# A message-passing kernel of four graph layers: edge arrays loaded in transfers of 96 and 15 rows, and layer 1's node stage rewritten

**Trace summary.** One profiled execution on the slowest core, in us unless ns is written; L12 is line 12 of the kernel. 1 busy time (PEld: TensorE's weight loads), 2 busy tenths in 40 slices (PEclk: granted clock), 3 DMA queues, 4 the chain that ended last, 5 costly groups with the idle time before them and its releaser, 6 DMA issues. The chain is left out here.

```text
span 5723.2 us, 77123 instructions
## 1 busy us (share of the span) xinstructions
PE 4340.5 (76%) x14421; PEld 2704.4 (47%) x14421; DVE 3967.4 (69%) x13233; ACT 2521.1 (44%) x7575; POOL 3345.5 (58%) x3571
## 2 busy tenths in 40 slices
PE   5677888878899997888888656666666467777774
PEld 3355666665444443333333334444444345555553
DVE  5566666666322225666666678888888789999998
ACT  3366666777222220000000245555554477766663
POOL 3677776760000005777777667777776477777772
PEclk9799999999999997656665677877788777777776
DMA  7899787876444443333333234444443355555553
GB/s 242 325 325 279 220 261 230 259 244 195 128 147 147 147 147 117 106 105 106 105 106 105 81 87 113 113 112 113 112 113 91 111 161 161 162 159 158 161 161 111
DMA packets 537854, 904.76 MB, mean 158 GB/s; under 512 B 74646, under 2 KB 397047, under 8 KB 532290
## 3 DMA queue, kind: packets, MB, share of 16 engines
q0 software_dynamic: 162608, 464.27, 27.4%
q1 hardware_dynamic: 374802, 435.88, 24.9%
HBM read 594.94 MB, written 308.81 MB: 158 GB/s over the span
## 5 line engine op out<-in xcount | busy, mean ns | idle before, releaser
L1637 POOL DMA_INDIRECT a_rows<-head_table,a_index x1664 | 1583.6, 952 | 537.2 <-issue 370.3
L1263 POOL DMA_INDIRECT e_rows<-msg_table,e_index x832 | 786.8, 946 | 1165.8 <-DVE e_index L1274 930.6
L1961 PE MATMUL a_psum<-a_rows,a_S 128*128 128x272 f32 (+1 forms) x3328 | 1214.1, 525 | 70.0 <-DVE agg L1856 68.9
L1324 PE MATMUL e_psum<-e_rows,e_S 128*128 128x256 f32 x1664 | 870.0, 640 | 184.9 <-DMA e_rows<-msg_table,e_index 121.6
L1227 POOL DMA_INDIRECT sorted<-e_sent,e_index x832 | 806.5, 969 | 333.4 <-issue 192.1
L1961 PEld LDWEIGHTS a_psum<-a_rows,a_S 128*128 128x128 f32 x3328 | 821.0, 263 | 287.4 <-DVE agg L1856 117.7
L1856 DVE TENSOR_TENSOR agg<-agg,a_psum 128x128 f32 (+2 forms) x3328 | 812.1, 284 | 79.5 <-PE a_psum L1961 61.7
L1324 PEld LDWEIGHTS e_psum<-e_rows,e_S 128*128 128x128 f32 x1664 | 388.3, 285 | 666.7 <-DMA e_rows<-msg_table,e_index 279.1
L1052 DVE TENSOR_TENSOR x<-x,e_pred 128x256 f32 x1072 | 451.1, 421 | 344.2 <-PE e_pred L1172 192.4
L742 PE MATMUL n_pm<-agg,n_hT 128*128 128x512 f32 x1568 | 686.6, 596 | 0.0
L1172 PE MATMUL e_pred<-e_back,e_S 128*128 128x256 f32 x2144 | 566.8, 403 | 63.5 <-DVE x L1052 36.7
(11 more groups left out here) (309 smaller groups left out, 5885.7 us busy)
## 6 DMA issues: line engine op xcount, KB each, us to landing
e_back<-sorted SPq DMA_DIRECT2D x268, 520.0 KB, 5.3
msg_table<-n_msg SPq DMA_DIRECT2D x49, 2048.0 KB, 7.5
a_loc_row<-loc_step SPq DMA_DIRECT2D x104, 512.0 KB
e_loc_row<-loc_half SPq DMA_DIRECT2D x104, 256.0 KB
a_rows<-head_table,a_index POOLq DMA_INDIRECT x1664
sorted<-e_back SPq DMA_DIRECT2D x24, 1040.0 KB
sorted<-zero SPq DMA_DIRECT2D x24, 1040.0 KB
sorted<-s_zeros POOLq DMA_DIRECT2D x16, 1040.0 KB
```

The source lines that it names most:

```text
L1263: nc.gpsimd.indirect_dma_start(rows[:, u, g, :], None, t["msg_table"][:, :], bass.IndirectOffsetOnAxis(ap=index[:, u, g:g + 1], axis=0)).t ...
L1324: last = nc.tensor.matmul(p_sum[g // 2][:, g % 2, :], S[:, u % 2, g, :], rows[:, u, g, :], start=True, stop=True)
L1637: nc.gpsimd.indirect_dma_start(rows[:, u, g, 0:F + H], None, t["head_table"][:, :], bass.IndirectOffsetOnAxis(ap=index[:, u, g:g + 1], axi ...
L1961: nc.tensor.matmul(p_sum[g % 4][:, 0:WL], S[:, u, g, :], rows[:, u, g, 0:WL], start=True, stop=True).then_inc(s["sum_done"], 1)
```

**Old kernel.**

| what | value |
|---|---|
| time, median of 3 | 5738.57 us (5736.27 to 5743.45) |
| the profiled execution: its own time, its span | 5724.9 us, 5723.2 us |
| TensorE, VectorE, ScalarE, GpSimd busy | 76%, 69%, 44%, 58% of the span |
| TensorE busy, granted clock, 1600 to 2000 us (node stage) | 100 of every 100 us, 1.00 |
| VectorE, ScalarE, GpSimd busy, 1600 to 1700 us | 22.34, 26.84, 0 us |
| TensorE busy and its clock, 1450 to 1475 us | 5.41 of 25 us, 0.52 |
| DMA share, 1300 to 1350, 1350 to 1400, 1400 to 1450 us (layer 0's last quads) | 0.73, 0.66, 0.53 |

**Reference program.**

```python
h = jnp.maximum(_layernorm(x, axis=-1), 0.0)
x = x + L0(h, weight, bias, src, dst, edge_weight)      # segment_sum(vals * (h @ weight)[src])
h = jnp.maximum(_layernorm(x, axis=-1), 0.0)
all_msg = jnp.einsum('nf,rfo->rno', h, weight)           # 16 products of 256x256 per node
msg = all_msg[rel_type, src] * norm
all_gate = jnp.einsum('nf,rf->rn', h, gate_weight[..., 0])
gate = jax.nn.sigmoid(all_gate[rel_type, src])[:, None]
x = x + jax.nn.relu(jax.ops.segment_sum(msg * gate, dst, num_segments=n_nodes))
...                                                      # two attention layers follow
```

**Change tried.** Each edge array's 111 full rows are loaded as 96 and 15 rows instead of in one transfer. Layer 1's node stage gets a function of its own. Its gate is no longer a matrix product: VectorE multiplies the normalized tile by gate weights that lie on every partition, a quarter of the relations at a time, and sums each relation's 256 products. The products go through 6 banks instead of 4, and VectorE empties 2 of 8 pairs, ScalarE 6. Statistics of 10 tiles are taken ahead of the first product, the others between the first tiles' work. The weights are loaded in 9 transfers among the loads of layer 0's last quads.

```diff
+    EVEN = FULL // 16 * 16
...
-                    sp.dma_start(raw[0:FULL, k, :], a[0:FULL * BP * P].rearrange("(p j) -> p j", p=FULL)).then_inc(loaded[k], 16)
+                    for lo, hi in ((0, EVEN), (EVEN, FULL)):
+                        sp.dma_start(raw[lo:hi, k, :], a[lo * BP * P:hi * BP * P].rearrange("(p j) -> p j", p=hi - lo)).then_inc(loaded[k], 16)
                     sp.dma_start(raw[FULL:NBP, k, 0:REST], a[FULL * BP * P:E].unsqueeze(0)).then_inc(loaded[k], 16)
...
-                    sp.wait_ge(loaded[k], 32)
+                    sp.wait_ge(loaded[k], 48)
...
+def message_weights(t):
+    flat_agg = t["agg"][:, :, :].rearrange("p t f -> p (t f)")
+    w = flat_agg[:, 0:2 * R * F].rearrange("p (c o) -> p c o", c=2)
+    gate_w = flat_agg[:, 2 * R * F:3 * R * F].rearrange("p (r f) -> p r f", f=F)
+    return w, gate_w
+def load_message_weights(sp, nc, t, ins, part):
+    w, gate_w = message_weights(t)
+    if part < 8:
+        c, r = part % 2, part // 2 * 4
+        sp.dma_start(w[:, c, r * F:(r + 4) * F].rearrange("p (r o) -> p r o", r=4),
+                     ins["L1_gnn_weight"][r:r + 4, c * P:(c + 1) * P, :].rearrange("r p o -> p r o")).then_inc(t["w1_in"], 16)
+    else:
+        with nc.allow_non_contiguous_dma(reason="gate weights, one column"):
+            sp.dma_start(gate_w.rearrange("p r f -> p (r f)"), ins["L1_gnn_gate_weight"].rearrange("r f a -> (r f a)").partition_broadcast(P)).then_inc(t["w1_in"], 16)
+def message_nodes(nc, t, ins):
+    PAIRS, BANKS, QUARTER = R // 2, 6, R // 4
+    CHUNKS = (slice(0, 10), slice(10, NT))
+    MORE = 6
+    BY_DVE = (2, 6)
+    BY_ACT = tuple(p for p in range(PAIRS) if p not in BY_DVE)
+    w, gate_w = message_weights(t)
     ctx = ExitStack()
     with ctx:
         def sb(n, shape, dt=F32):
+            return ctx.enter_context(nc.sbuf_tensor("n1_" + n, shape, dt))
+        def bank(n):
+            return ctx.enter_context(nc.psum_tensor("n1_" + n, [P, 512], F32))
+        sem = ctx.enter_context(semaphores(nc, "n1_"))
         def both(n):
             return [sem(n + "0"), sem(n + "1")]
         stats = sb("stats", [P, NT, 6])
         mean, diff, var, std = (sb(n, [P, NT]) for n in ("mean", "diff", "var", "std"))
+        rstd, shift, eps = sb("rstd", [P, NT]), sb("shift", [P, NT]), sb("eps", [P, 1])
+        h, hT = sb("h", [P, 3, F]), sb("hT", [P, 2, 2, P])
+        part, total, gate = sb("part", [P, 2, QUARTER, F]), sb("total", [P, 2, R]), sb("gate", [P, 2, R])
+        msg = sb("msg", [P, 2, R, F])
+        pT, pm = [bank(f"pT{i}") for i in range(2)], [bank(f"pm{i}") for i in range(BANKS)]
+        names = ["chain", "eps_set", "stat_done", "var_ready", "std_ready", "scale_ready", "normed", "turned", "copied", "filled",
+                 "by_act", "by_dve", "multiplied", "totalled", "gated"]
+        s = {n: sem(n) for n in names}
+        stored = both("stored")
+        table_rows = t["msg_table"].rearrange("(r t p) f -> t p r f", r=R, p=P)
+        def wait_emptied(pe, m):
+            if m < 0:
+                return
+            i, p = divmod(m, PAIRS)
+            if p in BY_DVE:
+                pe.wait_ge(s["by_dve"], i * len(BY_DVE) + BY_DVE.index(p) + 1)
+            else:
+                pe.wait_ge(s["by_act"], i * len(BY_ACT) + BY_ACT.index(p) + 1)
         with nc.Block() as block:
             @block.sync
             def _(sp):
+                for i in range(NT):
+                    sp.wait_ge(s["by_act"], (i + 1) * len(BY_ACT))
+                    sp.wait_ge(s["by_dve"], (i + 1) * len(BY_DVE))
+                    sp.dma_start(table_rows[i], msg[:, i % 2, :, :]).then_inc(stored[i % 2], 16)
+                for k in range(2):
+                    sp.wait_ge(stored[k], 16 * ((NT - k + 1) // 2))
+            @block.vector
+            def _(dve):
+                link = Chain(dve, s["chain"])
+                def bn(i):
+                    nc.vector.bn_stats(stats[:, i, :], t["x"][:, i, :]).then_inc(s["stat_done"], 1)
+                def variance(c):
...
+                def scales(c):
...
+                def gates(i, q):
+                    if i >= NT:
+                        return
+                    n = 4 * i + q
+                    if q == 0:
+                        dve.wait_ge(s["normed"], i + 1)
+                        freed(dve, s["gated"], i - 1)
+                    rels = slice(q * QUARTER, (q + 1) * QUARTER)
+                    freed(dve, s["totalled"], n - 1)
+                    nc.vector.tensor_tensor(part[:, n % 2, :, :], h[:, i % 3, :].unsqueeze(1).to_broadcast([P, QUARTER, F]),
+                                            gate_w[:, rels, :], ALU.mult).then_inc(s["multiplied"], 1)
+                    dve.wait_ge(s["multiplied"], n + 1)
+                    nc.vector.reduce_sum(total[:, i % 2, rels], part[:, n % 2, :, :], AX.X).then_inc(s["totalled"], 1)
+                def copy(i):
+                    if i >= NT:
+                        return
+                    freed(dve, s["filled"], (i - 1) * PAIRS)
+                    dve.wait_ge(s["turned"], i + 1)
+                    nc.vector.tensor_copy(hT[:, i % 2, :, :].rearrange("p c n -> p (c n)"), pT[i % 2][:, 0:F]).then_inc(s["copied"], 1)
+                def take(i, p):
+                    m = i * PAIRS + p
+                    dve.wait_ge(s["filled"], m + 1)
+                    dve.wait_ge(s["gated"], i + 1)
+                    freed(dve, stored[i % 2], 16 * (i // 2))
+                    nc.vector.tensor_tensor(msg[:, i % 2, 2 * p:2 * p + 2, :], pm[m % BANKS][:, :].rearrange("p (r f) -> p r f", r=2),
+                                            gate[:, i % 2, 2 * p:2 * p + 2].unsqueeze(2).to_broadcast([P, 2, F]), ALU.mult).then_inc(s["by_dve"], 1)
+                nc.vector.memset(eps[:, :], 1e-5).then_inc(s["eps_set"], 1)
+                first = CHUNKS[0].stop
+                for i in range(first):
+                    bn(i)
+                variance(0)
+                scales(0)
+                dve.wait_ge(t["w1_in"], 9 * 16)
+                copy(0)
+                for q in range(4):
+                    gates(0, q)
+                for i in range(NT):
+                    gates(i + 1, 0)
+                    gates(i + 1, 1)
+                    take(i, 2)
+                    for k in range(first + i * MORE, min(NT, first + (i + 1) * MORE)):
+                        bn(k)
+                    if i == (NT - first + MORE - 1) // MORE:
+                        variance(1)
+                    gates(i + 1, 2)
+                    copy(i + 1)
+                    gates(i + 1, 3)
+                    if i == (NT - first + MORE - 1) // MORE:
+                        scales(1)
+                    take(i, 6)
             @block.scalar
             def _(act):
+                def deviation(c):
+                    some = CHUNKS[c]
+                    act.wait_ge(s["var_ready"], c + 1)
+                    nc.scalar.activation(std[:, some], var[:, some], ACT.Sqrt, bias=eps[:, 0:1]).then_inc(s["std_ready"], 1)
+                def norm(i):
+                    if i >= NT:
                         return
+                    act.wait_ge(s["scale_ready"], 1 if i < CHUNKS[0].stop else 2)
+                    freed(act, s["turned"], i - 2)
+                    freed(act, s["totalled"], 4 * (i - 2))
+                    nc.scalar.activation(h[:, i % 3, :], t["x"][:, i, :], ACT.Relu, bias=shift[:, i:i + 1], scale=rstd[:, i:i + 1]).then_inc(s["normed"], 1)
+                def take(i, p):
+                    m = i * PAIRS + p
+                    act.wait_ge(s["filled"], m + 1)
+                    freed(act, stored[i % 2], 16 * (i // 2))
+                    for r in (2 * p, 2 * p + 1):
+                        last = nc.scalar.activation(msg[:, i % 2, r, :], pm[m % BANKS][:, r % 2 * F:(r % 2 + 1) * F], ACT.Copy,
+                                                    scale=gate[:, i % 2, r:r + 1])
+                    last.then_inc(s["by_act"], 1)
+                act.wait_ge(s["eps_set"], 1)
+                deviation(0)
+                norm(0)
+                norm(1)
+                for i in range(NT):
+                    act.wait_ge(s["totalled"], 4 * (i + 1))
+                    freed(act, s["by_dve"], len(BY_DVE) * (i - 1))
+                    nc.scalar.activation(gate[:, i % 2, :], total[:, i % 2, :], ACT.Sigmoid).then_inc(s["gated"], 1)
+                    act.wait_ge(s["gated"], i + 1)
+                    for p in BY_ACT:
+                        take(i, p)
+                        if p == BY_ACT[1]:
+                            norm(i + 2)
+                        if p == BY_ACT[2] and i == (NT - CHUNKS[0].stop + MORE - 1) // MORE:
+                            deviation(1)
             @block.tensor
             def _(pe):
+                def turn(i):
+                    if i >= NT:
+                        return
+                    pe.wait_ge(s["normed"], i + 1)
+                    freed(pe, s["copied"], i - 1)
```

(160 more changed lines are left out.)

**Predicted.** TensorE's products were taken to bound the longest of three changed stretches, layer 1's node stage. Gains of 18 (gates), 9 (head) and 12 (start) less 3 us (weights) gave 36 us, so 5702 us, range 5684 to 5720 us.

**After the run.** New time over old: 0.9913, so faster.

The kernel after takes 5693.04 us (5685.92 to 5699.69, 4 runs), the kernel before 5739.63 us in the same comparison: the ratio is 0.9913, with a 95% interval of 0.9892 to 0.9934, or 38 to 62 us less.

A forecast was written before the change was run, and what follows sets the result against it.

The forecast's parts named there:

- gates: Layer 1's node stage: dropping TensorE's gate products, 0.36 us per tile, saves about 18 us over 49 tiles.
- head: Node stage's start: with ten statistics first, the first product starts 14 us earlier; after a 5 us wait, 9 us stay.
- start: Kernel's start: without slow 111-row transfers, edge blocks and x arrive some 15 us earlier; about 12 us reach setup's end.
- weights among the quads: Layer 0's last quads: loading 6 MB of weights among them, at DMA share 0.53 to 0.73, costs about 3 us.
- the wait at the second tile: Node stage's head: TensorE waits some 5 us while VectorE makes first gates and part of the second tile's before the second copy.
- VectorE keeps up: Node stage: VectorE's gates, emptied pairs and copy take 11.5 us per tile, 14 us in the first seven, and fit narrowly.
- The case against it: Node stage: slow sums make VectorE need 15.4 us per tile, losing 49 us; about 5770 us; chance of any slower result 0.04.

**Why the prediction was right, and which terms were mis-sized.**

The prediction was 5702 us, a sum of 18 us (gates), 9 us (head), 12 us (start) less 3 us (weights among the quads), with 5684 to 5720 us as its range. Measured were 5693.04 us. The direction and the parts held; the three gains and the loss were all sized too small, and the sum was short by about 10 us.

The main cause of the measured 46.6 us is that three waits went at once. The edge arrays no longer come through transfers that keep few DMA engines busy (18.8 us, measured with the split loads alone: 5728.34 against 5747.17 us). The node stage's first product follows its first statistic after 7.19 instead of 21.76 us. And each of 49 tiles on a TensorE without a gap takes 13.95 instead of 14.40 us. With the loads put back, the rest of the change gave 26.4 us (5709.38 against 5735.73 us). By stretches of the traces that rest is 14.6 us in the head, 0.7 us between the last sum into x and the first statistic, and 17.0 us from the first node product to the next stage's first gather, less 5.1 us in the quads (the rows of layer 0 that are loaded and summed into x after its last message): 27.2 us.

- **The start: this term failed most.** The prediction took 111-row transfers at 76 to 78 GB/s as the cause, and that held. It then let only 12 of some 15 us reach the end of setup, because the DMA is full afterwards. Both steps were short. The first gather of edge blocks started 19.7 us earlier, not 15, and the first message product 18.9 us earlier with the loads alone and 22.8 us with the whole change (19.3 us on average over all profiles), so nothing that shows was lost on the way. The transfers that fill the DMA had moved forward too: the bulk of x was issued at 20.8 instead of 40.8 us, the first fill of a table at 46.7 instead of 66.3 us. That this is why a full DMA did not hold the chain back is a reading of the traces; no run tried it.
- **The gates: right mechanism, small size.** The prediction read 0.36 us per tile from the gap between the first gate product and the next large one. The period fell by 0.45 us, from 14.40 to 13.95 us, 22 us over 49 tiles. With a gate product put back on TensorE the tile took 14.41 us again, and its records show the same gap of 0.36 us (1714.83 to 1715.19): the rest lies outside that gap. The stage's stretch shortened by 17.0 us. Of the 5 us between, 2.85 are the wait at the second tile, 0.9 lie in the first tile's products, slower than the second's in both kernels (20 records in 11.28 against 8.85 us after, 32 in 15.55 against 13.98 us before), and 0.45 is a gate product that stood ahead of the first product already; about 1 us is not traced.
- **VectorE keeps up: held.** A quarter's product and its sum were put at 1.2 us each and took 1.22 us each; VectorE was busy 80 of 100 us where the prediction's 11.5 us per tile make 82. The case against it, sums so slow that VectorE needs 15.4 us per tile, fell with that. Its 5770 us was also added up wrongly: 49 us lost, 9 gained and 3 lost give 5770 us only with the start's full 12 us, and it said that the start gives little.
- **The head: the earlier product held, the wait was put too long, and it needs two parts.** The product was expected 14 us earlier and came 14.6 us sooner after the first statistic. The wait at the second tile was put at 5 us and took 2.85 us, so about 11.7 us stayed and not 9. The prediction credited only the statistics. With the weights loaded at the stage's start the first product stood 19.76 us after the first statistic, and with all 49 statistics first 20.55 us: either alone would have kept most of the old wait, since both ended at nearly the same time.
- **The weights among the quads: 5.1 us, not 3.** With the weights moved to the node stage the quads took 183.7 instead of 188.3 us. By the traces the whole cost came with the last transfer, 2 MB of gate weights copied to every partition, behind which one quad came 3.46 us late: the 10 quads from there took 32.1 to 32.9 us in four profiles with these loads and 27.4 to 28.2 us in four without, and the eight transfers of 512 KB ahead of them cost nothing that shows. No run moved the gate weights alone.

What stays open is whether layer 0's message stage (first to last message product) itself becomes a few microseconds longer when it starts earlier: it took 1106 to 1114 us in three profiles with undivided loads and 1116 to 1127 us in five with split ones, but on different chips. With the loads alone split, the times leave room for a loss of some 6 us.

**What to carry to other kernels.**

Count the DMA engines that a load can use before its bytes: here 13 us at one or two tenths of the engines, with everything behind them waiting, were worth 18.8 us, and the transfers behind them moved forward too. A small product between large ones on an engine without gaps can cost more than the gap in its records (0.45 against 0.36 us here); the period of the loop is the measure, and an engine with idle time can take the work over. Where two waits at the head of a stage end close together, both have to go: here either one alone, put back, took back some 13 of the 14.6 us.

**What the runs showed of the hardware that was not expected.**

- The 111-row transfers kept a share of 0.19 of the DMA engines busy, at 77 GB/s, for 12 us (10.8 to 22.8 us); with 96 and 15 rows the same slices show nine tenths and 232 to 351 GB/s, transfers of x among them.
- One 2 MB transfer that copies 16 KB to every partition, issued between loads of 520 KB, cost 5 us in a stretch whose DMA share had been 0.53 to 0.73, while eight transfers of 512 KB at every fourth load cost none that shows. Whether its size or its copying makes the difference, no run tells.
- The same stretch of the node stage took 700.1 us in three executions of different kernels, on more than one chip, while layer 0's message stage, which gathers and scatters by DMA, ranged from 1106 to 1127 us.
